# Square roots moved from ScalarE to GpSimd powers, joined K and Q decays, separate PSUM banks, and a new static order in an eight-core recurrent block

### What does this kernel compute?

```python
h = layernorm(x) * (1 + ca) + sa
# projections of h mixed with its predecessor in time
a, b = l2norm_by_head(proj(x_a, W_a)), l2norm_by_head(proj(x_b, W_b))
w, k = -softplus(proj(x_w, W_w)), tanh(proj(x_k, W_k))
def step(S, ins):                       # 1024 steps, 16 heads, S is 8x8
    Sa = einsum('bhvk,bhk->bhv', S, a_t)
    S = S * exp(w_t) + Sa * b_t + v_t * k_t
    return S, einsum('bhvk,bhk->bhv', S, r_t)
y = groupnorm_by_head(o) * gn_w + gn_b
x = x + ga * ((y * sigmoid(g)) @ W_o.T + b_o)
h = layernorm(x) * (1 + cb) + sb
# router: top 2 of 8 experts; all 8 experts and one shared expert are computed
x = x + gb * (shared(h) + sum(w_e * silu(h @ We1[e] + be1[e]) @ We2[e]))
```

### What was edited?

Four things are changed together. (1) Each ScalarE `Sqrt` goes, and so does the VectorE reciprocal ahead of it; GpSimd raises to the power -0.5 instead (18 small instructions). Where the root was also spread over a head, ScalarE still does the spreading, as a `Copy`. (2) A tile's regions are laid out Q, K, B instead of B, K, Q, so that the decay of the right half of K and that of the left half of Q are one GpSimd instruction over 128 elements per partition, not two over 64; the projections a and b, the two halves of the products, and the operands sent change places with it. (3) The P trees use PSUM bank 6 alone, the K and Q sums of own tiles bank 5 alone (they alternated between 5 and 6), and the feed-forward keeps bank 2 to itself. (4) The table `PLAN` is new, and with it the order of the steps on every engine.

```diff
-PROJ = ["b", "a", "w", "k", "v", "r", "g"]
-B0 = 0
-K0 = B0 + N
-Q0 = K0 + N
-P0 = Q0 + N
+PROJ = ["a", "b", "w", "k", "v", "r", "g"]
+Q0 = 0
+K0 = Q0 + N
+B0 = K0 + N
+P0 = B0 + N
...
-    "act_ln1": [8.71, 15.2],
-    "act_ln2": [120.58, 144.22, 164.25, 183.52],
-    "act_norm": [15.29, 20.04, 24.67, 30.35, 43.22, 48.68, 62.33, 79.69],
+    "act_norm": [20.14, 24.48, 32.38, 33.77, 52.26, 59.2, 68.77, 97.53],
-    "dve_inv": [14.5, 19.1, 24.06, 30.04, 42.39, 48.37, 61.98, 79.16],
+    "pool_groot": [120.35, 139.9, 159.39, 179.17],
+    "pool_half": [5.08],
+    "pool_lnroot": [13.45, 17.79],
+    "pool_root": [19.85, 24.2, 32.42, 33.37, 51.84, 59.22, 73.27, 106.43],
+    "pool_root2": [124.74, 145.66, 164.69, 184.21],
...
-        ps_p = bank[2]
+        ps_p = bank[6]
...
         def ps_kq(t):
-            return bank[5 + t % 2]
+            return bank[5 if is_own(t) else 5 + t % 2]
...
+        def right_left(t, l):
+            h = 2 ** l
+            both = send[t % SENDS][:, Q0 + h:Q0 + h + 2 * (K0 - Q0 - h)].rearrange("p (x y i) -> p x y i", x=2, i=h)
+            return both[:, :, ::2, :]
+
+        def decays(t, l):
+            return dec[:, span(t)] if l == 0 else lam[l - 1][:, :]
...
-                            wait(pe, "rank_kq2", (t - 1) * RANKS[2])
+                            wait(pe, "rank_kq2", (t if t > PRE else t - 1) * RANKS[2])
...
+                            if t == PRE:
+                                pe.wait_ge(ev("rank_kq2"), PRE * RANKS[2])
...
-                    if n_ == 2:
-                        pe.wait_ge(ev("rank_p2"), OWN)
-                        pe.wait_ge(ev("gv2"), OWN)
...
-                if step == "act_ln1":
-                    act.activation(ln1_rstd[:, some], ln1_var[:, some], ACT.Sqrt).then_inc(ev("ln1_rstd"), 1)
...
                 if step == "act_norm":
-                    act.wait_ge(ev("inv_done"), t + 1)
+                    act.wait_ge(ev("norm_root"), t + 1)
...
-                    act.activation(ab_wide[t % 2][:, :].rearrange("p (h k) -> p h k", k=K), bc(by_head, [128, HEADS, K]), ACT.Sqrt)\
+                    act.activation(ab_wide[t % 2][:, :].rearrange("p (h k) -> p h k", k=K), bc(by_head, [128, HEADS, K]), ACT.Copy)\
...
-                if step == "act_ln2":
-                    act.activation(ln2_rstd[:, own(t):own(t) + 1], ln2_var[:, own(t):own(t) + 1], ACT.Sqrt).then_inc(ev("ln2_rstd"), 1)
...
+                if step == "pool_lnroot":
+                    pool.tensor_tensor(ln1_rstd[:, some], ln1_var[:, some], neg_half[:, 0:PRE], ALU.pow).then_inc(ev("ln1_rstd"), 1)
+                if step == "pool_root":
+                    pool.wait_ge(ev("floor_done"), t + 1)
+                    pool.tensor_tensor(ab_rn[t % 2][:, :], ab_both[t % 2][:, :], neg_half[:, :], ALU.pow).then_inc(ev("norm_root"), 1)
+                if step == "pool_groot":
+                    pool.wait_ge(ev("gn_var"), own(t) + 1)
+                    pool.tensor_tensor(gn_inv[:, own(t), :], gn_var[:, own(t), :], neg_half[:, :], ALU.pow).then_inc(ev("gn_root"), 1)
+                if step == "pool_root2":
+                    pool.wait_ge(ev("ln2_step"), own(t) * 4 + 4)
+                    pool.tensor_tensor(ln2_rstd[:, one], ln2_var[:, one], neg_half[:, 0:1], ALU.pow).then_inc(ev("ln2_root"), 1)
...
-                        for x, (at, by) in enumerate(((k_l, lam_r), (q_r, lam_l))):
-                            to = terms_kq[l][:, x, :, 2 ** l].rearrange("p (g i) -> p g i", i=2 ** l)
-                            pool.tensor_tensor(to, at, bc(by, [128, N >> (l + 1), 2 ** l]), ALU.mult).then_inc(ev(f"dec_kq{l}"), 1)
+                        by = decays(t, l).rearrange("p (g x o) -> p x g o", x=2, o=1)
+                        to = terms_kq[l][:, :, :, 2 ** l].rearrange("p x (g i) -> p x g i", i=2 ** l)
+                        pool.tensor_tensor(to, right_left(t, l), bc(by, [128, 2, N >> (l + 1), 2 ** l]), ALU.mult).then_inc(ev(f"dec_kq{l}"), 1)
...
-                if step == "dve_inv":
-                    dve.reciprocal(ab_rn[t % 2][:, :], ab_both[t % 2][:, :]).then_inc(ev("inv_done"), 1)
...
-                if step == "dve_ginv":
-                    dve.reciprocal(gn_inv[:, m, :], gn_var[:, m, :]).then_inc(ev("gn_inv"), 1)
...
-                if step == "dve_inv2":
-                    dve.reciprocal(ln2_var[:, one], ln2_var[:, one]).then_inc(ev("ln2_step"), 1)
```

More of the change, by code:

```diff
@@ L48 @@
 PLAN = {
[L49 to L59, removed]
@@ L69 @@
[L69 to L75, removed]
@@ L89 @@
[L89 to L95, removed]
@@ L136 @@
[L136 to L144, removed]
-    "dve_rt_sinv": [132.67, 151.66, 172.55, 191.67],
@@ L146 @@
-    "dve_rt_sum": [132.28, 151.29, 172.08, 191.3],
-    "dve_rt_top": [128.56, 149.45, 170.52, 188.92],
-    "dve_rt_tot": [132.47, 151.48, 172.27, 191.49],
-    "dve_rt_u": [132.86, 151.88, 172.86, 191.96],
-    "dve_rt_w": [133.62, 153.68, 173.54, 192.85],
-    "dve_scores0": [66.2, 85.24, 99.07, 117.91],
-    "dve_scores1": [69.47, 69.75, 91.11, 91.39, 110.97, 111.4, 122.08, 122.37],
-    "dve_scores2": [73.13, 94.93, 116.39, 128.1],
-    "dve_start": [0.6],
-    "dve_stat": [5.91, 6.11, 6.51, 6.71, 10.48, 10.68, 11.08, 11.28],
@@ L165 @@
-    "pe_front": [10.21, 14.11, 18.69, 23.56, 28.89, 37.58, 51.56, 64.29],
-    "pe_gates": [5.31],
-    "pe_gn": [113.58, 140.3, 159.82, 179.09],
-    "pe_hidden": [122.55, 125.47, 130.66, 134.48, 135.37, 136.5, 139.41, 140.52, 146.85, 149.98, 150.87, 153.76, 154.89, 158.04, 158.93, 161.61,
-        164.27, 166.01, 169.03, 170.14, 173.03, 174.16, 177.31, 178.2, 180.74, 183.4, 184.51, 188.56, 189.45, 192.33, 193.47, 196.13, 197.02, 199.68,
-        200.57, 203.23],
-    "pe_late": [12.01, 16.11, 21.15, 25.56, 32.27, 35.32, 47.69, 66.77],
@@ L215 @@
-    "pool_s": [106.62, 107.83, 124.19, 133.6, 144.9, 150.92, 157.74, 164.09],
-    "pool_u": [39.29, 46.71, 51.91, 75.94, 85.32, 104.28, 128.35, 134.81],
-    "sp_send": [29.31, 34.27, 41.76, 66.62, 73.14, 94.93, 116.18, 127.76],
-    "sp_send_m": [46.72, 51.68, 61.64, 78.58, 85.19, 106.92, 132.76, 144.69],
-    "sp_store": [155.03, 173.35, 192.76, 207.75],
+    "act_center": [118.43, 137.97, 158.21, 178.03],
+    "act_cond": [3.67],
+    "act_dec": [18.56, 22.62, 27.31, 31.56, 38.59, 44.48, 63.56, 83.09],
@@ new lines @@
+    "act_g": [35.71, 41.88, 48.5, 65.32],
+    "act_gate": [36.06, 42.23, 50.32, 68.5],
+    "act_gates": [9.51],
+    "act_gn": [120.63, 138.15, 158.39, 179.89],
+    "act_gnc": [118.25, 137.8, 158.03, 177.85],
+    "act_h1": [14.62, 18.87, 23.28, 27.8, 33.41, 39.48, 44.74, 60.06],
+    "act_h2": [125.8, 147.81, 166.18, 186.07],
+    "act_k": [18.39, 22.89, 27.13, 31.39, 40.69, 48.3, 63.83, 82.9],
+    "act_m": [47.05, 55, 65.14, 84.47, 87.42, 106.9, 130.32, 152.51],
+    "act_mix": [10.09, 10.35, 10.62, 10.88, 11.15, 11.42, 11.68],
@@ new lines @@
+    "act_norm": [20.14, 24.48, 32.38, 33.77, 52.26, 59.2, 68.77, 97.53],
+    "act_qb": [17.75, 22.15, 26.36, 30.9, 43.52, 51.02, 62.94, 81.02],
+    "act_r": [36.32, 42.5, 59, 76.87],
+    "act_rt_copy": [135.83, 156.91, 175.86, 195.79],
+    "act_rt_logit": [129.13, 151.8, 170.15, 190.01],
+    "act_rt_relu": [127.14, 149.76, 168.15, 188.04],
+    "act_rt_tanh1": [130.25, 152.45, 170.82, 190.68],
+    "act_rt_tanh2": [133.97, 155.93, 173.95, 193.97],
+    "act_silu": [128.07, 129.19, 132.17, 136.72, 140.36, 142.71, 143.79, 146.7, 148.17, 150.71, 153.93, 159.97, 161.05, 162.13, 165.07, 167.07,
+        169.07, 170.98, 172.06, 174.77, 176.03, 178.81, 180.08, 182.74, 184.07, 186.96, 188.3, 190.89, 192.89, 194.66, 196.68, 198.45, 200.23, 202,
+        203.78, 205.55],
@@ new lines @@
+    "act_sq": [17.46, 21.69, 26.65, 28.15, 38.28, 44.17, 63.25, 82.59],
+    "act_u": [52.08, 57.66, 73.74, 84.65, 92.54, 114.12, 134.06, 156.02],
+    "act_v": [18.04, 22.44, 26.96, 32.2, 35.88, 42.06, 50.14, 68.33],
+    "act_w": [18.21, 21.98, 24.66, 31.19, 36.5, 43.83, 60.41, 82.39],
+    "dve_add": [54.75, 55.49, 56.01, 56.53, 57.06, 57.58, 58.2, 58.72, 59.57, 60.29, 61.28, 61.8, 62.32, 62.84, 63.36, 63.88, 64.85, 65.49, 66.25,
[6 rows of a table added]
+    "dve_aggr": [12.01, 12.15, 12.77, 12.91, 15.43, 16.69, 17.25, 17.39],
@@ new lines @@
+    "dve_aggr2": [124.27, 144.76, 164.07, 183.81],
+    "dve_b": [19.58, 24.74, 33.88, 39.86, 55.27, 60.43, 74.49, 107.61],
+    "dve_copy": [108.92, 113.6, 128.43, 133.14, 145.54, 151.51, 166.62, 173.14],
+    "dve_edge": [28.96],
+    "dve_expert": [134.47, 134.82, 140.71, 141.68, 145.05, 145.83, 148.75, 149.69, 155.86, 156.83, 158.12, 162.92, 164.21, 165.89, 168.22, 170.07,
+        172.78, 173.83, 176.02, 177.11, 179.05, 181.67, 184.73, 185.34, 186.23, 189.34, 191.52, 194.46, 194.81, 195.93, 197.95, 199.72, 201.5,
+        203.27, 205.05, 206.82],
@@ new lines @@
+    "dve_eye": [5.17],
+    "dve_fab": [19.5, 23.99, 28.85, 33.55, 44.76, 52.54, 66.39, 85.08],
+    "dve_fb": [19.29, 23.79, 28.52, 33.22, 41.87, 52.29, 66.13, 84.8],
+    "dve_gate": [121.79, 142.52, 161.34, 181.29],
```

(202 more changed lines are left out.)

62 lines of the change are left out of this document (removed), and 100 rows, old and new, of the table PLAN.

### What does the profiler show before the change?

How to read it: one execution, slowest core, us unless ns; L and a number is a source line. 1 busy time by engine, 2 the same in 40 slices (tenths; PEclk the granted TensorE clock), 3 DMA queues, 4 the chain that set the end, 5 groups by cost and what they waited for, 6 DMA issues and landing times. The chain is left out here.

```text
span 238.5 us, 4546 instructions; the slowest of 8 cores (234.2 to 238.5 us)
## 1 busy us (share of the span) xinstructions
PE 191.5 (80%) x1276; PEld 165.5 (69%) x1276; DVE 146.3 (61%) x616; ACT 117.4 (49%) x317; POOL 128.2 (54%) x245
## 2 busy tenths in 40 slices
PE   1458888899839939666267779999999999999993
PEld 1358776699739819542165436999989899989993
DVE  4382246433485995779877696758999944425122
ACT  2277868654515403100002024369758975996551
POOL 6001678899995986998799679580222200000000
PEclk9999799999967985989659657999999999999999
DMA  5599401747321554360504340660500000000000
GB/s 101 155 325 278 186 1 41 203 118 191 99 59 45 136 142 130 82 176 13 164 1 133 92 127 3 169 188 0 156 23 12 0 3 11 4 0 1 14 0 11
DMA packets 21448, 21.44 MB, mean 90 GB/s; under 512 B 2726, under 2 KB 20784, under 8 KB 21168
## 3 DMA queue, kind: packets, MB, share of 16 engines
q1 hardware_dynamic: 20992, 20.77, 31.1%
q10 hardware_dynamic: 432, 0.39, 1.0%
HBM read 6.21 MB, written 0.26 MB: 27 GB/s over the span
## 5 line engine op out<-in xcount | busy, mean ns | idle before, releaser
L805 ACT ACTIVATE late<-bank,vec 128x128 f32<-128x128 f32 x144 | 40.5, 370 | 14.1 <-PE bank L503 14.0
L503 PE MATMUL bank<-mul,ones_hd 128*128 128x128 f32 (+2 forms) x72 | 29.6, 506 | 12.4 <-POOL mul L871 7.6
L503 PE MATMUL bank<-late,w 128*128 128x128 f32 x288 | 39.0, 284 | 0.1
L503 PE MATMUL bank<-w,late 128*128 128x128 f32 x288 | 38.0, 279 | 1.0 <-ACT late L805 1.0
L503 PEld LDWEIGHTS bank<-late,w 128*128 128x128 f32 x288 | 35.3, 195 | 2.6 <-issue 1.6
L503 PEld LDWEIGHTS bank<-w,late 128*128 128x128 f32 x288 | 34.4, 192 | 2.4 <-ACT late L805 1.8
L503 PE MATMUL bank<-m_terms,ident 128*128 128x128 f32 x144 | 23.6, 334 | 11.1 <-issue 9.7
L1144 DVE TENSOR_REDUCE bank<-terms 128x8 f32<-128x72 f32 x128 | 29.6, 231 | 2.6
L503 PEld LDWEIGHTS bank<-m_terms,ident 128*128 128x128 f32 x144 | 22.2, 244 | 12.8 <-issue 12.6
L1137 DVE TENSOR_TENSOR terms<-bank,moves 128x64 f32<-128x64 f32 x128 | 28.2, 220 | 4.1 <-DMA moves<-send 1.5
L503 PEld LDWEIGHTS bank<-mul,ones_hd 128*128 128x128 f32 x72 | 12.7, 215 | 20.2 <-POOL mul L871 11.8
(11 more groups left out here) (170 smaller groups left out, 334.0 us busy)
## 6 DMA issues: line engine op xcount, KB each, us to landing
ops<-send SPq DMA_DIRECT2D x64, 128.0 KB, 2.6
w<-in_w SPq DMA_DIRECT2D x2, 2304.0 KB, 14.6
moves<-send SPq DMA_DIRECT2D x32, 128.0 KB, 2.5
moves<-send SPq DMA_DIRECT2D x32, 64.0 KB, 2.1
x_tok<-in_x SPq DMA_DIRECT2D x2, 256.0 KB, 5.4
late<-in_w SPq DMA_DIRECT2D x2, 256.0 KB, 6.8
late<-in_wmod ACTq DMA_DIRECT2D x1, 256.0 KB, 6.7
out<-x_tok SPq DMA_DIRECT2D x4, 64.0 KB, 1.5
```

The costliest lines, as they stand in the source:

```text
L503: return pe.matmul(out, lhs_t, rhs, start=start, stop=stop)
L805: act.activation(hid[n_ % 2][:, m, :], ps_ffn[n_ % 3][:, m * N:(m + 1) * N], ACT.Silu, bias=vec[:, BE1 + part * HB + m:BE1 + part * HB + m ...
```

### What were the times without the change?

| what | value |
|---|---|
| median of 3 runs | 240.15 us (239.73 to 240.35) |
| profiled execution | 240.35 us, span 238.5 us on its slowest core |
| spans of the eight cores | 234.2 to 238.5 us |
| TensorE matmul busy | 191.5 us (80%), 1276 instructions |
| VectorE busy | 146.3 us (61%) |
| ScalarE busy | 117.4 us (49%) |
| of it activation table loads | 29 of 1283 ns each |
| GpSimd busy | 128.2 us (54%) |
| mean granted TensorE clock | 0.906 of full speed on the slowest core |

### Did it help?

Change in run time: +7.4%.

The time rose, by a factor of 1.0737 (95% interval 1.0706 to 1.0768), which is about 257.9 us against 240.2. Before: 240.25 us, median of 12.

A forecast was written before the change was run, and what follows sets the result against it. GpSimd and VectorE were taken to bound the kernel from about 36 to 144 us, then TensorE. Loads in first tiles (3), loads in the tail (4) and the middle (1) gave 240 - 3 - 4 - 1 = 232 us, between 225 and 239.

The forecast's parts named there:

- the price of a power: On GpSimd: 18 powers, unpriced by any row, estimated at 0.2 to 0.4 us each, giving back 4 to 7 us.
- The way to the other side: Tree path: roots queue behind 2.6 us products on in-order GpSimd, powers 1 us or more; about 244 us, slower 0.12.
- Table loads: On ScalarE: 29 loads of 1.28 us fall to two or fewer; most of these 35 us lie beside the path.
- the 7 us on the path: Table loads on the path: about 3 us in the first tiles' head norms, another 3 to 4 us in the tail.
- Joined decays: On GpSimd: 48 decays of about 0.32 us become 24 of about 0.46 us, 4.4 us less.
- Order and banks: Middle: at most a microsecond or two from shorter norms and new order; separate banks, with waits lifted and added, count zero.

### Why was the prediction wrong?

The forecast was 232 us (225 to 239), and the undisturbed runs took 257.9.

**What failed: the price of a power.** A power was put at 0.2 to 0.4 us, after small and medium products, 4 to 7 us for all 18, so that GpSimd's total would stay level. The trace shows 2.90 us over 16 elements per partition (12 times), 1.07 over 4 and 0.56 over 1: 39.1 us, and GpSimd went from 128.2 to 163.1 us. This is the main cause of the result: the slow powers, on GpSimd, in the path. With the 18 powers as products of about 0.22 us in the same places, and nothing else changed, the kernel took 230.1 us instead of 257.9; with the powers put alone into the kernel before, in its old order, it went from 240.2 to 271.8 us. A power's duration grows with the elements per partition, (2.90 - 0.56) / 15 = 0.156 us for each, while the products, from 0.64 us over 256 to 2.61 over 1024, pay (2.61 - 0.64) / 768 = 0.0026 us; a power took some 60 times as much. "GPSIMD Engine Reference" of the Trainium skill, in the section "Elementwise — side-by-side cycle accounting", gives 4497 ns for an add over 2048 elements, by an estimate from this figure 0.0022 us per element. The products of this trace are near that (0.0026 us), and the powers are not.

**Where the powers hit.** In the forecast the powers were only a sum on GpSimd, with no wait of another engine behind them. Eight head norms lie ahead of the tree of their tile, on the engine that was already the fullest of that stage (107 of 143 us): with only these as products the kernel took 239.8 us, 18 less, and the first feed-forward started at 136.1 us and not at 156.5. The eight late ones, a group norm's and a layer norm's for each own tile, hold up the output projection and the feed-forward: with only these as products it took 248 to 249 us, 9 less, and in the changed kernel the group norm's powers are on the chain that ended last in all four own tiles. TensorE waited 10.3 us on the spread head norms up to 157 us, where it had no such wait before.

**The way to the other side.** The prediction named slow powers on an in-order engine as what could make it slower, at 1 us or more each and 244 us. That mechanism happened; its size was 2.9 us for the 12 larger powers, and the kernel took 257.9.

**Table loads.** 29 became 1, as forecast, and about 7 us were expected of it. In the order before, with the loads and reciprocals away and 18 short products (about 4 us) put on GpSimd, the kernel took 239.2 us, a ratio of 0.9956: about 1 us in all. What the loads alone were worth there, without those products, was not measured. That some loads stood on the chain that ended last, at 204 and 205.5 us, did not make them worth their length: behind the first feed-forward TensorE had 4.8 us of gaps with the loads (91.5 busy of 96.3) and 4.7 without (90.9 of 95.6). "ScalarE: Activation LUTs" of the Trainium skill, in the section "What ACT_TABLE_LOAD costs", measures about 1283 ns for one load; by that, the trace agrees (1283 ns). The price of a load was right; the 7 us on the path did not come.

**Joined decays.** Forecast 4.4 us less on GpSimd (24 x 0.18 is 4.3), measured 3.4 (0.45 and 0.51 us per joined one, for two of 0.32 to 0.35). That held.

**Order and banks.** At most one or two microseconds were expected of the middle from the new order and shorter norms, and nothing of the banks. With cheap products in the powers' places, the new kernel took 230.1 us and the order before 239.2, so joined decays, banks and new order together gain 9 us. Which of the three does it was not tried, nor whether the sums on one bank slow the trees. The gain also hangs on the roots being off ScalarE: with reciprocals and roots back on VectorE and ScalarE the new kernel took 248.1 us in its one undisturbed run, 8 more than the kernel before.

**The rest of the sum.** With products of about 0.22 us, which is within the price that was assumed for a power, the changed kernel took 230.1 us, near the forecast of 232. That is in part luck: the loads were to give 7 us and gave about 1, and order and decays were to give about 1 and gave 9.

### What carries over to other kernels?

An operation that no row of the trace prices must not be booked like its neighbours of the same shape: measure it alone first. Here its price (2.9 us for 16 elements per partition) decided the sign of a change that gained 10 us with products in its place (240.2 to 230.1). Before work is moved from a half idle engine to one that is the fullest of its stage, ask what it costs there and who waits behind it. A long total of table loads is no promise either: taking away 28 of them here, for 18 short products on GpSimd, gave 1 us.
